# One level of Strassen's scheme for the large product of a fused convolution and low-rank-gated layer

### Which function is being tuned?

```python
# x: (64, 64, 1024), f32
y = conv1d(x, weight, taps=9, padding=4, groups=4) + (cond_128 @ c_weight.T)[:, :, None] + bias[None, :, None]
z = einsum('bsd,od->bso', y, W) + b              # 4096 rows x 1024 x 1024
u = einsum('bsd,edr->ebsr', y, A)                # 8 experts of rank 16
m = einsum('ebsr,ero,e->bso', u, B, p_scores)
gamma = minimum(0.5 * norm(z) / (norm(m) + 1e-6), 1.0)    # norms over the last axis
out = x + z + gamma * m
```

### What does the change do?

In place of 24 block products (two tiles by two halves by six chunks), steps 2 to 15 make 21: chunks k and k + 3 (k = 0, 1, 2) form a two by two block product that takes seven products in place of eight; chunks 6 and 7 stay plain. DVE makes four sums S1 to S4 of blocks of y for each step, which are split as y is; GpSimd makes T1 to T3 and N4 from the weights once. All four quarters of z now have a PSUM bank of their own. The sums between products are made by ACT, which copies one bank into another, onto which TensorE then goes on to add (bank 0 to 1, 1 to 2, 2 to 3); the bias b is copied into the bank first; the product P5, which two quarters share, is kept in SBUF and added by DVE. The convolution is also summed onto a bank that ACT has seeded with the odd part and the biases, there is one such bank in place of two, and DVE turns y straight from it. The squares are taken per bank, and x is added per half. Steps 0 and 1 are made with all 24 products. Of the parts for ACT and DVE the diff below leaves out the lines taken away.

```diff
-ODD, EVEN = NB * I, NB * (I + 1)
-RAW = EVEN + 3 * ODD
-WARM = 46
+ODD, ROW = NB * I, NB * (I + 1)
+
+SU = 3
+PLAIN = 2 * SU
+
+MAIN, TWICE = 3 * SU, 2 * (KT - PLAIN) + SU
+B11, B21, B22, N4 = range(4)
+T1, T2, T3 = range(3)
+S1, S2, S3, S4 = range(4)
+
+PIECES = (((0, 1), (3, 4), (6, 7), (2, 5)), ((0, 1), (3, 4), (6, 7), (5, 2)))
+WARM = 24
...
+        z_ps = ctx.enter_context(nc.psum_tensor("z_ps", [P, 4, BANK], F32))
         m_ps = ctx.enter_context(nc.psum_tensor("m_ps", [P, H, BANK], F32))
+        conv_ps = ctx.enter_context(nc.psum_tensor("conv_ps", [P, BANK], F32))
+        odd_side = ctx.enter_context(nc.psum_tensor("odd_side", [P, BANK], F32))
+        odd_ps = odd_side[:, 0:ODD].rearrange("p (n i) -> p n i", n=NB)
...
+            def conv_odd(t, g):
                 pe.wait_ge(x_lo_ready, group_count(t, g))
+                pe.wait_ge(conv_seeded, group_count(t, g) - 1)
+                three(odd_side[:, 0:ODD], [window(g, 1)]).then_inc(odd_done, 1)
+
+            def conv_rest(t, g):
+                pe.wait_ge(conv_seeded, group_count(t, g))
+                for s in range(2):
+                    mm = onto(conv_bank(t, g)[:, :, s, :], [window(g, 2 * s)])
                 mm.then_inc(conv_done, 1)
...
+            def classical(f, par, w, h, chunks):
+                return onto(z_ps[:, 2 * w + h, :],
+                            [(y_tile(y_hi, s_hi, f, par, k, w), y_tile(y_lo, s_lo, f, par, k, w),
+                              w_block(w_hi, wc_hi, k, h), w_block(w_lo, wc_lo, k, h)) for k in chunks])
+
+            def plain(f, par, w, h):
+                return classical(f, par, w, h, range(PLAIN, KT))
+
+            def product(bank, left, right):
+                return onto(z_ps[:, bank, :], [(*left(i), *right(i)) for i in range(SU)])
...
             def step(t, par, turn):
-                f, fp = t - 1, 1 - par
-                u(f, fp)
-                for part in range(3):
-                    z(f, fp, 0, 0, part)
-                conv(t, 0)
-                z(f, fp, 0, 0, 3)
-                for part in range(3):
-                    z(f, fp, 0, 1, part)
-                conv(t, 1)
-                z(f, fp, 0, 1, 3)
+                f, r = t - 1, t - 3
+                pe.wait_ge(y_lo_ready, 4 * f + 2)
+                pe.wait_ge(z_seeded[0], f + 1)
+                product(0, y_of(par, 0, 0), w_of(B11)).then_inc(p1_done, 1)
+                m(f - 1, 1)
+                conv_odd(t, 0)
+                pe.wait_ge(z_seeded[1], f + 1)
+                product(0, y_of(par, SU, 0), w_of(B21))
+                plain(f, par, 0, 0).then_inc(z_done[0], 1)
+                conv_rest(t, 0)
+                u(f, par)
+                pe.wait_ge(s_lo_ready, 2 * r + 2)
+                product(1, s_of(S2), t_of(T2)).then_inc(p6_done, 1)
+                pe.wait_ge(u_lo_ready, f + 1)
+                conv_odd(t, 1)
+                pe.wait_ge(e_seeded, r + 1)
+                product(0, s_of(S1), t_of(T1)).then_inc(p5_done, 1)
+                pe.wait_ge(z_seeded[2], f + 1)
+                product(2, s_of(S3), t_of(T3)).then_inc(p7_done, 1)
+                conv_rest(t, 1)
+                conv_odd(t, 2)
+                product(1, s_of(S4), w_of(B22))
+                plain(f, par, 0, 1).then_inc(z_done[1], 1)
                 m(f, 0)
-                for part in range(2):
-                    z(f, fp, 1, 0, part)
-                conv(t, 2)
-                for part in range(2, 4):
-                    z(f, fp, 1, 0, part)
-                conv(t, 3)
-                for part in range(4):
-                    z(f, fp, 1, 1, part)
-                m(f, 1)
-
-            steps(pe, step)
-            u(STEPS - 1, 1)
-            for w in range(W2):
-                for h in range(H):
-                    if (w, h) == (W2 - 1, H - 1):
-                        m(STEPS - 1, w)
-                    for part in range(4):
-                        z(STEPS - 1, 1, w, h, part)
-                if w < W2 - 1:
-                    m(STEPS - 1, w)
+                conv_rest(t, 2)
+                conv_odd(t, 3)
+                pe.wait_ge(z_seeded[3], f + 1)
+                product(2, y_of(par, SU, 1), w_of(N4))
+                plain(f, par, 1, 0).then_inc(z_done[2], 1)
+                conv_rest(t, 3)
+                plain(f, par, 1, 1).then_inc(z_done[3], 1)
...
+            def seed(t, g):
+                act.wait_ge(odd_done, odd_count(t, g))
+                act.wait_ge(y_turned, group_count(t, g) - 1)
+                for n in range(NB):
+                    put = act.activation(conv_bank(t, g)[:, n, :, :],
+                                         odd_ps[:, n, :].unsqueeze(1).to_broadcast([P, 2, I]), ACT.Identity,
+                                         bias=row_add[:, g, bass.ds(t * NB + n, 1)])
+                put.then_inc(conv_seeded, 1)
...
+            def s_high(f, g0):
+                act.wait_ge(s_steps, 8 * f + 4 * g0 - 12)
+                act.wait_ge(z_done[1], f)
+                copy(s_hi[:, :, :, :].rearrange("p j i (n g0 o) -> p g0 (j i) n o", n=NB, g0=2)[:, g0],
+                     s_raw[:, :, :, :, :].rearrange("p j i n o -> p (j i) n o")).then_inc(s_hi_ready, 1)
...
+            def pass_on(src, dst, done, f):
+
+                act.wait_ge(done, f - 1)
+                act.wait_ge(z_squared[dst], f)
+                copy(z_ps[:, dst, :], z_ps[:, src, :]).then_inc(z_seeded[dst], 1)
+
+            def seed_e(f):
+                act.wait_ge(z_squared[0], f + 1)
+                act.wait_ge(b_differs, 1)
+                copy(z_ps[:, 0, :], half_of(b_rows, 1)).then_inc(e_seeded, 1)
+
+            def keep_e(f):
+                act.wait_ge(p5_done, f - 1)
+                act.wait_ge(z_squared[3], f)
+                copy(e_kept[:, :], z_ps[:, 0, :]).then_inc(e_ready, 1)
+
+            def seed_a(f):
+                act.wait_ge(e_ready, f - 2)
+                copy(z_ps[:, 0, :], half_of(b_rows, 0)).then_inc(z_seeded[0], 1)
+
+            def square_bank(f, j, added=True):
+                w, h = divmod(j, 2)
+                if added:
+                    act.wait_ge(x_added[j], f + 1)
+                if not is_step(f, 0):
+                    act.wait_ge(norms_ready, W2 * f + w - 1)
+                act.wait_ge(z_done[j], f + 1)
+                act.activation(z_ps[:, j, :] if added else half_of(squares[:, :].bitcast(BF16), 0), z_ps[:, j, :],
+                               ACT.Square, accum_out=ssq[:, w, 2 * h:2 * h + 1]).then_inc(z_squared[j], 1)
+
+            def square_zb(f, w):
+                act.wait_ge(zb_ready, 2 * f - 3 + w)
+                act.wait_ge(norms_ready, W2 * f + w - 1)
+                act.wait_ge(m_squared, W2 * f + w)
+                act.activation(half_of(squares[:, :].bitcast(BF16), 0), zb[:, :], ACT.Square,
+                               accum_out=ssq[:, w, 2:3]).then_inc(z_squared[2 * w + 1], 1)
+
+            def square_m(f, w):
+                act.wait_ge(z_squared[2 * w + 1], f + 1)
+                if not is_step(W2 * f + w, 0):
+                    act.wait_ge(m_squared, W2 * f + w)
                 act.wait_ge(m_done, W2 * f + w + 1)
                 act.activation(squares[:, :].bitcast(BF16), m_ps[:, :, :].rearrange("p h c -> p (h c)"), ACT.Square,
+                               accum_out=ssq[:, w, 1:2]).then_inc(m_squared, 1)
...
             def step(t, par, turn):
                 f = t - 1
+                more = not is_step(t, LAST)
+                pass_on(0, 1, p1_done, f)
+                s_high(f, 1)
+                seed(t, 0)
+                square_m(f - 1, 1)
+                square_bank(f, 0)
+                seed_e(f)
+                x_high(t, 2)
                 u_high(f)
+                y_high(t, 1 - par, 0)
+                pass_on(1, 2, p6_done, f)
+                seed(t, 1)
+                keep_e(f)
+                pass_on(2, 3, p7_done, f)
+                seed(t, 2)
+                seed_a(f + 1)
                 x_high(t, 3)
+                y_high(t, 1 - par, 1)
+                square_zb(f, 0)
                 square_m(f, 0)
+                seed(t, 3)
                 if more:
                     x_high(t + 1, 0)
+                y_high(t, 1 - par, 2)
+                square_bank(f, 2)
                 if more:
                     x_high(t + 1, 1)
+                s_high(t, 0)
+                y_high(t, 1 - par, 3)
+                square_zb(f, 1)
...
             def turn_y(t, g):
+                dve.wait_ge(conv_done, 4 * t + g + 1)
+                if is_step(t, 0, 1):
+                    if 4 * t + g > 2:
+                        dve.wait_ge(y_lo_ready, 4 * t + g - 2)
+                else:
+                    dve.wait_ge(y_lo_ready, 4 * t + (3 if g == 3 else 0))
+                    if g == 3 or not is_step(t, 2):
+                        dve.wait_ge(s_steps, 4 * (2 * t + (g - 5, g - 5, -4, -3)[g]))
+                dve.transpose(yt[:, y_slot(t, g), :, :].rearrange("p n j -> p (n j)"),
```

(253 more changed lines are left out.)

677 lines of the change are left out of this document (361 added, 316 removed).

### What does the profiler show before the change?

One profiled execution on the slowest core, in us unless ns is written; L12 is line 12 of the kernel. 1 busy time (PEld: TensorE's weight loads), 2 busy tenths in 40 slices (PEclk: granted clock), 3 DMA queues, 4 the chain that ended last, 5 costly groups with the idle time before them and its releaser, 6 DMA issues.

```text
span 535.9 us, 8074 instructions
## 1 busy us (share of the span) xinstructions
PE 520.8 (97%) x2777; PEld 449.2 (84%) x2777; DVE 347.6 (65%) x543; ACT 184.8 (34%) x292; POOL 209.8 (39%) x196
## 2 busy tenths in 40 slices
PE   7789999999999999999999999999999999999994
PEld 7677888888888888888888888888888888888883
DVE  5998485784747667474775748577474767748423
ACT  6463343323433323342332424332243332333211
POOL 2673444243444325344233544324344432533220
PEclk9989999999999999999999999999999999999998
DMA  8715242231414223132231413223141422331101
GB/s 282 313 41 194 82 157 80 100 119 59 157 39 154 82 83 132 59 131 65 105 130 47 169 44 133 79 98 118 59 159 38 156 80 98 118 99 63 54 21 58
DMA packets 20892, 56.98 MB, mean 106 GB/s; under 512 B 2320, under 2 KB 2960, under 8 KB 20880
## 3 DMA queue, kind: packets, MB, share of 16 engines
q1 hardware_dynamic: 20880, 56.83, 30.3%
HBM read 40.05 MB, written 16.78 MB: 106 GB/s over the span
## 4 chain that ended last, share of the span: by engine, by line
PE 91%; DVE 5%; issue 3%; POOL 1%; ACT 0%; DVEq 0%; POOLq 0%
PE z_ps L276 62%; PE conv_ps L276 8%; PE side L276 8%; PE m_ps L276 8%; PE odd_ps L276 4%; PE m_ps L340 1%; DVE yT_lo L543 1%; DVE wt_lo L543 1%; DVE xs_lo L543 1%; POOL x_keep L749 0%; DVE yt L566 0%; DVE y L578 0%; DVE a_lo L543 0%; DVE y L558 0%; PE side L359 0%
## 5 line engine op out<-in xcount | busy, mean ns | idle before, releaser
L276 PE MATMUL z_ps<-wt_hi,yT_hi 128*128 128x512 f32 x512 | 200.3, 391 | 3.7 <-DVE yT_lo L543 3.7
L762 POOL TENSOR_TENSOR x_in<-x_in 128x256 f32<-128x256 f32 x120 | 100.9, 863 | 259.7 <-DMA x_in<-in_xc 259.7
L276 PE MATMUL z_ps<-wt_lo,yT_hi 128*128 128x512 f32 x512 | 200.1, 391 | 0.0
L276 PE MATMUL z_ps<-wt_hi,yT_lo 128*128 128x512 f32 x512 | 199.2, 389 | 0.0
L276 PEld LDWEIGHTS z_ps<-wt_hi,yT_hi 128*128 128x128 f32 x512 | 96.4, 188 | 22.1 <-POOL wt_lo L769 2.4
L276 PEld LDWEIGHTS z_ps<-wt_hi,yT_lo 128*128 128x128 f32 x512 | 96.2, 188 | 20.6
L276 PEld LDWEIGHTS z_ps<-wt_lo,yT_hi 128*128 128x128 f32 x512 | 96.4, 188 | 17.0
L425 ACT ACTIVATE xs_hi<-x_in 128x768 fp32r<-128x768 f32 (+1 forms) x62 | 52.1, 841 | 149.5 <-PE conv_ps L276 143.5
L749 POOL TENSOR_TENSOR x_keep<-x_keep,zb 128x1024 f32<-128x1024 f32 x29 | 70.7, 2438 | 32.3 <-DVE zb L599 32.3
L425 ACT ACTIVATE yT_hi<-yt 128x512 fp32r<-128x512 f32 x64 | 40.5, 633 | 121.1 <-DVE yt L566 121.1
L543 DVE TENSOR_TENSOR xs_lo<-x_in,xs_hi 128x768 fp32r<-128x768 f32 (+1 forms) x62 | 72.4, 1168 | 5.0 <-ACT xs_hi L425 4.8
(11 more groups left out here) (67 smaller groups left out, 628.6 us busy)
## 6 DMA issues: line engine op xcount, KB each, us to landing
x_keep<-in_x SPq DMA_DIRECT2D x32, 512.0 KB, 3.8
x_in<-in_xc SPq DMA_DIRECT2D x62, 258.0 KB, 2.7
out<-x_keep SPq DMA_DIRECT2D x31, 512.0 KB, 2.6
stage<-in_w SPq DMA_DIRECT2D x4, 512.0 KB, 6.3
x_keep<-in_w SPq DMA_DIRECT2D x4, 512.0 KB, 10.5
stage<-in_xc SPq DMA_DIRECT2D x2, 258.0 KB, 5.3
zb<-in_toep SPq DMA_DIRECT2D x4, 128.0 KB, 4.7
b_rows<-in_b SPq DMA_DIRECT2D x1, 512.0 KB, 9.4
```

What stands on the lines that cost most here:

```text
L276: mm = pe.matmul(ps, a, b, start=(first and i == 0 and k == 0), stop=(last and i == len(pairs) - 1 and k == 2))
L762: pool.tensor_tensor(differences(t, g, s), even_blocks(t, g)[:, :, s:s + I], odd_blocks(t, g), ALU.subtract).then_inc(differences_ready, 1)
```

### What were the times without the change?

| | us |
|---|---|
| time, median of 3 runs | 538.78 |
| profiled execution, its own time | 538.0 |
| span in the profile | 535.9 |
| TensorE (PE) busy | 520.8 (97%) |
| VectorE (DVE) busy | 347.6 (65%) |
| ScalarE (ACT) busy | 184.8 (34%) |
| GpSimd (POOL) busy | 209.8 (39%) |
| chain that ended last: PE | 91% |
| chain that ended last: DVE | 5% |

### What did the forecast say?

It took a closed chain of handovers among DVE, ACT and TensorE as the bound, 35.7 us a turn against 32. Thirteen turns at 3.7 us more give 48 us, plus about 3 outside the loop: 590 us, range 568 to 610.

### What happened to the run time?

New time over old: 1.1915, so slower.

The changed kernel takes 641.41 us (median of 4 runs, 639.31 to 644.4) against 538.54 us before in the same sessions: a ratio of 1.1915, with a 95% interval of 1.185 to 1.1979. The profiled execution has a span of 637.5 us, against 535.9.

What follows compares the result with a forecast made beforehand.

Steps and rivals of the forecast that it cites:

- Nine matmuls fewer save 2.1 us a step if TensorE stays fed: In each of 14 steps, seven products for eight remove nine 512-column matmuls, about 2.1 us; a fed step takes 29 us.
- A ring of handovers sets the turn: In the loop, one closed chain through DVE, ACT and TensorE runs once per step and outlasts the 32 us now.
- TensorE waits about 6 us in each step: In each loop step, TensorE was expected to idle about 6 us because results from DVE and ACT come late.
- The ring takes 35.7 us: One loop turn's closed chain takes some 35.7 us against 32; thirteen turns at 3.7 us more give 48 us.
- TensorE's 14.3 us: In each turn, 42 wide and 39 narrow matmuls, from the bank copy up to the second group's convolution: 14.3 us.
- 21.4 in the sum: The closed chain's part outside TensorE: DVE's links about 10.6 us, ACT's 10.3 and handovers 0.5 us a turn.
- The copy of bank 0 to bank 1 lets TensorE go on: In each step, ACT's copy releases TensorE for 14.3 us of matmuls; the next step's copy closes the chain.
- Three us for the weights' differences and the tail: Outside the loop, forming the weights' differences ahead of it and a longer tail add about 3 us.
- the strongest way to the other side: Links 15% shorter or some already done, so the chain hides behind TensorE's 30 us: near 520 us; chance of faster 0.13.

### Why was the prediction wrong in size, and right in the cause?

**The main cause.** The changed kernel is slower because of the order in which ACT, DVE and GpSimd do their work, not because of what they or TensorE have to do. Their programs, each strictly in order, form a ring with TensorE that takes 38.32 us a turn, while TensorE's work in a turn is about 30 us. With the same instructions in another order (seven moves on ACT and DVE, one move and one wait on GpSimd) the kernel took 538.51 us in place of 641.41, a turn 30.32 us, and TensorE was busy in 298.66 of 300 us. About 24.5 us are lost ahead of the loop besides; that order leaves most of them standing, and the shorter turns make up for them.

**Nine matmuls fewer save 2.1 us a step if TensorE stays fed: right in kind, smaller in size.** With TensorE fed, a turn is 30.32 us against 31.78 us before, 1.46 us less. The saving of the block products is real; the changed kernel just never gets to it. Of the 0.6 us that are missing about 0.14 are idle time of TensorE; the rest was not traced.

**A ring of handovers sets the turn, so the kernel gets slower: right.** The chain of the changed kernel comes back to the same instruction after 38.33 us, and passes from DVE to ACT to TensorE and back. That TensorE waits about 6 us in each step is right too: its three largest waits add up to 67.8 us between 150 and 600 us, 5.8 us a turn.

**The ring takes 35.7 us: wrong, and TensorE's 14.3 us are the term that was mis-sized.** A turn takes 38.32 us, so it costs 6.54 us and not 3.7, and the loop 78.5 us and not 48. In one turn, from the trace, the prediction's own ring (copy, TensorE up to the second group's convolution, then DVE and ACT by turns to the next copy) has 20.7 us on DVE and ACT with the handovers, against 21.4 in the sum. TensorE's part, from the copy's end to the end of that convolution (341.92 to 359.52 us), has 17.6 us against 14.3. Two things were left out of it:

- The first 15 matmuls behind the bank copy take 5.3 us in place of 3.45 (5.1 to 6.5 in the twelve turns), since TensorE's granted clock falls to 0.50 in them, after its wait of 3.87 us. The sum had all of TensorE's work at the full clock.
- TensorE then waits 1.1 us for the seed of the convolution, which ends a second branch of the ring that the sum does not have: DVE's x_lo, y_lo and four sums at the head of the turn, then ACT's s_hi and the seed. These DVE instructions take 5.9 us there while GpSimd works beside them, and 2.8 us in the one turn in which it stood still. The Trainium skill ("SBUF — State Buffer", section "Who interferes with whom") says that a DVE instruction with two inputs in SBUF contends with a GpSimd instruction that reads SBUF; these have two such inputs, and the trace agrees: 0.88 us in place of 0.35 for a sum. With GpSimd ordered out of the way, on top of five moves on ACT and DVE, the kernel went from 587.73 to 563.94 us.

Since the two branches end within 1.4 us of each other in every turn, curing one brought little: with GpSimd's addition made later alone, the kernel took 631.96 us.

**The copy of bank 0 to bank 1 lets TensorE go on: right as a wait, wrong as the only way round.** The prediction's ring went through this copy; the chain of the measured kernel goes past it, through the sums, s_hi and the seed of the convolution. With the copy issued early alone, TensorE's largest wait was gone and the kernel took 665.83 us, 24 us more: TensorE ran up to the seed and waited there, 6.7 us at a stretch, with the low clock behind it in work that lies on the ring. The Trainium skill ("Perfetto Trace Analysis", section "Optimization Strategy") advises to look for the gaps on the engine that limits and for what blocks it there; here the longest gap named a link that had about 1 us to spare in most turns, and only the chain named the one that bound.

**Three us for the weights' differences and the tail: wrong.** Ahead of the loop about 24.5 us went. In the kernel's stretch from 40 to 72 us TensorE is busy for 21.68 us of 32 at a mean granted clock of 0.84. From its waits up to 120 us, and DVE's timeline:

```profile
PE odd_side L354 <- DVE u_lo L851: 6.8, 1, 6.8
...
39.98 2.05 DVE L851 TENSOR_TENSOR xs_lo<-x_in,xs_hi 128x768 fp32r<-128x768 f32 x1
...
83.46 0.95 DVE L851 TENSOR_TENSOR xs_lo<-x_in,xs_hi 128x768 fp32r<-128x768 f32 x1
```

The longest wait, 6.8 us, is for u_lo on DVE, which stands in DVE's program behind x_lo and y_lo; an x_lo takes 2.05 us while GpSimd forms the weights' differences and 0.95 at 83 us. This is read from the trace; no run changed it, so what makes the 24.5 us stays open. The run with all the moves bears out their size: it reaches u of step 2 some 23 us late by the same count, gains 12 x 1.46 = 17.5 us in the loop and about 5 us behind it, and ends where the kernel before does.

**A kernel near 520 us, the strongest way to the other side: not reached in any run.** With the ring hidden it was 538.5 us: the time lost ahead of the loop was not in that sum, and a fed turn saves 1.46 us and not 2.1.

### What carries over to other kernels?

When a change gives back engine time by making engines hand results to each other more often, the order of each in-order program decides whether it pays: look for a closed chain of one turn, and compare its length with the busy time of the engine that should limit. The longest wait of that engine need not be on this chain; a wait that is cured while a second branch ends at nearly the same time comes back elsewhere, so moves are to be tried together. And a duration holds for the company and the clock that it was measured in: a sum over a new schedule has to ask what runs beside each link, and what clock TensorE has behind a wait.

### What did the runs show of the hardware that was not expected?

- DVE's subtractions and sums with both inputs in SBUF took two and a half to three times as long beside GpSimd's work: 0.88 us in place of 0.35 for 192 columns, 2.28 in place of 0.75 for the two parts of y_lo.
- After one and the same wait, 3.85 to 3.88 us, the low clock began at different moments. In six of twelve turns TensorE's 512-column slots were 0.43 us from the first full one on, in two from the second matmul on, and in the other four they were 0.23 us for the first 0.6 to 1.3 us of work and only then 0.43 (granted clock 1.00, then 0.50). The 15 matmuls behind the wait took 5.1 to 6.5 us so, in place of 3.45. The price of an idle stretch is thus paid in the work behind it, and in a loop that idles like this once a turn it comes back every turn: the mean granted clock was 0.94 in the changed kernel's loop (150 to 550 us), and 1.00 with all the moves (150 to 450 us), where no wait of TensorE was longer than 0.4 us.
